# A two-pass row normalisation and a packed spectrum for v, in a 64-channel two-layer image kernel

## Chip, cores and metric

The kernel runs on one core of a Trainium2 chip, all in float32. The metric is the time of one execution on the device in microseconds (us), the median over several runs. The work is eight images of 64 x 256 x 256, one after the other in a loop over images; each engine (PE is TensorE, ACT ScalarE, DVE VectorE, POOL GpSimd, SP the queue that issues DMAs) has its own instruction stream, written out by hand, with semaphores between the streams.

## The reference, cut to what matters

Layer 0 is a convolutional block that the change does not touch. Layer 1 takes its result `x`, normalised per pair of channels, and computes the following, with E = 76, E4 = 4 E and P = 8 (8 x 8 patches); `v_a`, `qka` are absolute values, `v_p`, `qkp` the phase of v and the difference of the phases of q and k. The result is added to `x`.

```python
hidden = jnp.einsum('bchw,oc->bohw', x, w_hidden)
hdw = lax.conv_general_dilated(hidden, w_dw, window_strides=(1, 1), padding='SAME', dimension_numbers=('NCHW', 'OIHW', 'NCHW'), feature_group_count=E4)
q, k, v, v_value = jnp.split(hdw, 4, axis=1)
qf = jnp.fft.rfft2(_patch(q))
kf = jnp.fft.rfft2(_patch(k))
vf = jnp.fft.rfft2(_patch(v)) * fft_param
vf = _replace_denormals(vf)
qk = _replace_denormals(qf * kf)
...
out1 = jnp.fft.irfft2(lax.complex(v_a * jnp.cos(qkp), v_a * jnp.sin(qkp)), s=(P, P))
out2 = jnp.fft.irfft2(lax.complex(qka * jnp.cos(v_p), qka * jnp.sin(v_p)), s=(P, P))
out3 = jnp.fft.irfft2(lax.complex(qka * jnp.cos(qkp), qka * jnp.sin(qkp)), s=(P, P))
out1 = _layernorm(_unpatch(out1), ln1_w, ln1_b)
...
cat = jnp.concatenate([v_value * out1, v_value * out2, v_value * out3], axis=1)
return jnp.einsum('bchw,oc->bohw', cat, w_proj)
```

## The kernel before, in words

Layer 1 of an image is cut into 128 **units** (NSB): a row of patches (8 pixel rows) is four units (SBROW), and a unit is four blocks of 128 pixels, which gives tiles of 128 pixels x 304 channels, or of 108 frequencies x 304 (4 blocks x 76 channels). The units are software-pipelined over five steps. In step m each engine runs, in the order written in its function `layer1`, pieces of unit m (convolution, forward transform), of unit m-1 (denormal guard, products, norms), of unit m-2 (amplitudes, inverse transform, layer norm) and of units m-3 and m-4 (final normalisation, transposition, projection, residual). The first eight steps and the last ones are written out; the rest is a loop of eight steps.

- **PE**, step m: `conv` (the four blocks into PSUM banks 0 to 3), `transpose_cat` of unit m-3 in three pieces (banks 4, 0, 1; it waits for `cat_done`, and its second and third piece for the evacuation of the conv's banks 0 and 1), `idft` of m-2 (banks 5 to 7), `dft` of m (back into banks 0 to 3) and `project` of m-3.
- **ACT**, step m: `thresholds` (L898) of m-1, three tiny operations `rstds` (L905 to L909) of m-3, in three steps of four one piece of `normalise_rows` (L880), `copy_vv` (L918), `spectrum_squares` (L913) of m-1, four evacuations of the conv (`evacuate`, L890), three of the transposition (L941), `logs` (L928), the spectrum of q (L949 to L953), `deviation_squares` (L924), the spectrum of k (the same lines) and `roots` (L934) of m-1.
- **DVE**, step m: `spectra` (L1359 to L1370) of m-2, which waits for `roots`, `residual1` (L1441), `guard` (L1335) of m-1, `normalised` (L1430) of m-3, `crossed` (L1345 to L1351), `norms` (L1389, L1391), in every second step `next_stats` (L1162), `log_sums` (L1397), `deviations` (L1413, L1415) of m-2, `v_times_param` (L1380) of m, `gated` and `variances`.
- **POOL**, step m: `newton` (L1039, L1042, L1045) of m-3: it waits for `rstds`, and `normalised` waits for it.

`normalise_rows` turns the rows that SP has loaded (`xraw`: tap rows 0 and 1 on the two halves of the partitions, then tap row 2 on both halves, one of them shifted by one pixel) into `ynorm`, channel rows turned to columns (`p r w -> p w r`). A row of patches takes three operations: one over 128 partitions for the first plane, and two over 64 for the second plane, which have different column offsets. The next row of patches is normalised while the present one is computed; `yp_done` tells PE and SP that it is there. The first row of an image is normalised ahead of its first convolution.

The 8 x 8 transform is a matmul over 128 pixels. For q and k one matmul by `FC` gives real and imaginary parts packed in 128 rows, and `spectrum` takes them apart in four ACT operations. For v two matmuls by `FR` and `FI` give 108 rows each, and DVE's `v_times_param` reads both from PSUM.

Of the kernel before, what the change touches and what calls it, by code (L numbers as in the profile page):

```python
# [18 lines left out]
ACT = mybir.ActivationFunctionType  # L19
AX = mybir.AxisListType  # L20

C, H, W = 64, 256, 256
# [40 lines left out]
def build(nc, B, io, out):  # L63
    ctx = ExitStack()
    with ctx:
# [15 lines left out]
        AREA = 45400  # L81
# [34 lines left out]
        FR = sb("FR", [128, NR])  # L116
        FI = sb("FI", [128, NR])
# [36 lines left out]
        xraw = carve(128, 2 * P * W).rearrange("p (a r w) -> p a r w", a=2, w=W)  # L154
# [12 lines left out]
        lnn = carve(NR, 2 * SBN).rearrange("p (a n) -> p a n", a=2)  # L167
        lsum = carve(NR, SBN)
# [155 lines left out]
        USES = 7 * NSB  # L324
# [4 lines left out]

        conv_bank = (0, 1, 2, 3)  # L330
        dft_bank = (0, 1, 2, 3)
# [6 lines left out]
        def tuse(m, s, k):  # L338
            return 7 * m - 9 + k if s < NSB else 7 * NSB - 9 + 3 * (m - NSB) + k

        def use(m, s, k):
            return 4 * m + k if s < 3 else 7 * m - 6 + k
# [48 lines left out]
        def _(sp):  # L391
# [30 lines left out]
            with sp.Fori(0, B) as b:  # L422
# [126 lines left out]
        def _(pe):  # L549
# [18 lines left out]
            with pe.Fori(0, B) as b:  # L568
# [115 lines left out]
                def conv(n, t, row):  # L684
# [25 lines left out]
                def dft(n, t):  # L710

                    pe.wait_ge(hdw_done, b * 4 * NSB + 4 * n + 4)

                    for k, (matrix, part) in enumerate(((FC, 0), (FC, 1), (FR, 2), (FI, 2))):

                        if k < 2 and t >= 3:
                            pe.wait_ge(ft_done, b * EMPTIED + tout(n, t, k + 1) + 1)
                        cols_ = 128 if k < 2 else NR
                        mm(psum[0:cols_, dft_bank[k], 0:SBN], matrix[:, :], hdw[:, t % 4, :, part * E:part * E + E],  # L719
                           start=True, stop=True).then_inc(dft_done, 1)  # L720

                def transpose_cat(n, t, m, s):
# [3 lines left out]
                    for k, rows in enumerate(rows3):  # L726
# [5 lines left out]
                        if k >= 1 and s == NSB:  # L732
                            pe.wait_ge(ft_done, b * EMPTIED + out_(m - 1, s - 1, k - 1) + 1)
# [35 lines left out]
        def _(act):  # L769
            fn = nc.scalar.activation  # L770
            with act.Fori(0, B) as b:
# [101 lines left out]
                def normalise_rows(row, k, part):  # L873
# [5 lines left out]
                    p0, p1, a, w0 = ((0, 128, 0, 1), (0, 64, 1, 1), (64, 128, 1, 0))[part]  # L879
                    i = fn(ynorm[p0:p1, k, a, w0:w0 + W, :], xraw[p0:p1, a].rearrange("p r w -> p w r"),  # L880
# [659 lines left out]
```

## Time and profile before

| | |
|---|---|
| runs shown (three) | 26919.9, 26920.37, 26933.68 us; median 26920.37 |
| profiled execution | 26918.7 us, its span 26916.9 |
| busy over the span | PE 90%, DVE 85%, ACT 75%, POOL 20% |
| granted TensorE clock over the span | 0.966; 1.00 over 1300 to 3500 us (layer 1 of the first image) |
| busy in those 2200 us | PE 2135.76, DVE 1950.60, ACT 1854.60, POOL 477.71 |
| DMA queue | 21.7% of 16 engines' span, 51 GB/s |

Busy time counts what an engine runs. It does not tell which engine the others wait for: with four streams that hand each unit round several times, that has to be read from the waits of one step.

### The profile page before, as it was taken

The numbers are of one execution on the slowest core, as the hardware profiler recorded it, in microseconds if no ns is written. First come the engines' busy times: TensorE is split into PE (matmuls) and PEld (weight loads), VectorE is DVE, ScalarE is ACT, GpSimd is POOL, SyncE is SP. The second block draws the span as 40 slices with busy tenths as digits, with TensorE's granted clock in tenths as the row PEclk, the third lists the DMA queues.
The fourth block names the chain that finished last, engine by engine and source line by source line (L and its number), as shares of the span: only waits on it lengthen the run. The fifth ranks groups of instructions, "written<-read, shape, count | busy, mean of one in ns | idle before, by whom it ended". The sixth has DMA issues, their size and how long they took to land.

```text
span 26916.9 us, 372091 instructions
## 1 busy us (share of the span) xinstructions
PE 24291.5 (90%) x104762; PEld 15660.7 (58%) x104762; DVE 22746.5 (85%) x30521; ACT 20295.8 (75%) x32088; POOL 5503.8 (20%) x5124
## 2 busy tenths in 40 slices
PE   5799997999979999799997999979999799997999
PEld 2466654666446664466644666456664566645666
DVE  6788887888878888788887888878888788887888
ACT  3688866888668886688866888668886688866887
POOL 0222212222122221222212222122221222212222
PEclk9899998999989999899998999989999899998999
DMA  2222212222122221222213222132221322113221
GB/s 49 75 49 51 48 32 74 48 50 48 33 75 51 49 50 28 76 50 48 50 28 80 50 51 48 24 82 48 50 48 25 83 52 49 45 25 85 50 48 45
DMA packets 1187769, 1379.34 MB, mean 51 GB/s; under 512 B 52390, under 2 KB 1120530, under 8 KB 1121170
## 3 DMA queue, kind: packets, MB, share of 16 engines
q1 hardware_dynamic: 1187347, 1374.72, 21.7%
q8 instruction: 142, 2.33, 0.0%
q14 instruction: 280, 2.29, 0.0%
HBM read 1104.11 MB, written 270.34 MB: 51 GB/s over the span
## 4 chain that ended last, share of the span: by engine, by line
issue 33%; PE 29%; ACT 29%; POOL 2%; SPq 2%; DVE 2%; ACTq 1%; DMA 1%; POOLq 0%; DVEq 0%
ACT arena L880 11%; PE psum L681 6%; PE psum L682 6%; PE psum L702 6%; PE psum L739 4%; PE psum L719 3%; ACT arena L950 3%; ACT arena L898 3%; ACT arena L953 2%; ACT arena L952 2%; POOL arena L999 2%; PE psum L703 2%; ACT arena L890 2%; PE psum L748 1%; ACT arena L913 1%
## 5 line engine op out<-in xcount | busy, mean ns | idle before, releaser
L702 PE MATMUL psum<-WA,arena 128*128 128x304 f32 x24576 | 7078.8, 424 | 262.8 <-ACT arena L880 250.3
L702 PEld LDWEIGHTS psum<-WA,arena 128*128 128x128 f32 x24576 | 4593.4, 190 | 2148.5 <-issue 641.4
L1030 POOL TENSOR_SCALAR arena<-arena 128x12 f32<-128x12 f32 x1024 | 844.8, 825 | 13374.7 <-DVE arena L1422 13374.7
L880 ACT ACTIVATE arena<-arena,cols 64x2048 f32<-64x2048 f32 (+1 forms) x768 | 3094.7, 4031 | 168.7 <-DVE arena L1326 144.2
L1237 DVE SCALAR_TENSOR_TENSOR arena<-arena,tap_w 128x512 f32<-128x512 f32 x4096 | 3094.5, 756 | 145.4
L703 PE MATMUL psum<-WB,arena 128*128 128x304 f32 x8192 | 2767.2, 419 | 0.0
L739 PE MATMUL psum<-consts,arena 128*128 128x128 f32 (+1 forms) x12288 | 1819.0, 286 | 736.5 <-ACT arena L890 477.4
L913 ACT ACTIVATE arena<-arena 108x1824 f32<-108x1824 f32 x1024 | 1756.1, 1715 | 952.8 <-DVE arena L1335 952.8
L1045 POOL TENSOR_TENSOR arena<-arena 128x12 f32<-128x12 f32 x1024 | 2092.3, 2043 | 187.8 <-POOL arena L1042 187.8
L1335 DVE SCALAR_TENSOR_TENSOR arena<-arena 108x1824 f32<-108x1824 f32 x1024 | 2094.3, 2045 | 26.0 <-ACT arena L898 26.0
L949 ACT ACTIVATE arena<-psum 96x304 f32<-96x304 f32 x2048 | 860.2, 420 | 1659.3 <-PE psum L719 1633.9
L739 PEld LDWEIGHTS psum<-consts,arena 128*128 128x128 f32 (+1 forms) x12288 | 1274.4, 130 | 1424.8 <-ACT arena L890 737.8
L796 ACT ACTIVATE arena<-psum,cols 64x512 f32<-64x512 f32 (+1 forms) x3312 | 2078.3, 650 | 32.2
L681 PE MATMUL psum<-arena,GR 108*128 108x304 f32 x6144 | 2087.7, 421 | 0.0
L682 PE MATMUL psum<-arena,GI 108*128 108x304 f32 x6144 | 2076.0, 419 | 0.0
L703 PEld LDWEIGHTS psum<-WB,arena 128*128 128x128 f32 x8192 | 1558.5, 190 | 540.8 <-issue 2.4
L898 ACT ACTIVATE arena<-arena,cols 108x1824 f32<-108x1824 f32 x1024 | 1843.5, 1800 | 19.8 <-issue 18.9
L748 PE MATMUL psum<-arena,WP 128*64 128x256 f32 (+1 forms) x12288 | 1714.7, 397 | 5.4 <-ACT arena L941 5.4
L602 PE MATMUL psum<-arena,K 128*128 128x512 f32 x3840 | 1710.8, 591 | 0.0
L1413 DVE TENSOR_REDUCE arena<-psum 128x12 f32<-128x912 f32 x1024 | 1134.3, 1108 | 664.9 <-PE psum L682 659.7
L941 ACT ACTIVATE arena<-psum 128x512 f32<-128x512 f32 (+1 forms) x3072 | 1592.7, 621 | 80.8 <-PE psum L739 80.3
L1370 DVE SCALAR_TENSOR_TENSOR arena<-arena 108x608 f32<-108x608 f32 x2048 | 1543.2, 795 | 53.4 <-DVE arena L1364 21.6
(175 smaller groups left out, 44599.4 us busy)
## 6 DMA issues: line engine op xcount, KB each, us to landing
arena<-x_scratch SPq DMA_DIRECT2D x1016, 512.0 KB, 7.9
arena<-in_x SPq DMA_DIRECT2D x804, 512.0 KB, 6.4
x_scratch<-arena SPq DMA_DIRECT2D x256, 512.0 KB, 9.3
arena<-x_scratch SPq DMA_DIRECT2D x512, 256.0 KB, 3.9
out<-arena SPq DMA_DIRECT2D x512, 256.0 KB, 9.2
arena<-band_scratch SPq DMA_DIRECT2D x8, 1344.0 KB, 5.7
arena<-x_scratch SPq DMA_DIRECT2D x8, 448.0 KB, 4.7
band_scratch<-arena SPq DMA_DIRECT2D x1, 1344.0 KB, 4.9
```

The source lines that it names most:

```text
L681: mm(o, GR[:, :], z[:, 0, :], start=True, stop=False)
L682: mm(o, GI[:, :], z[:, 1, :], start=False, stop=True).then_inc(idft_done, 1)
L702: mm(o, pixels(q, slice(0, 128), 0, dx), WA[:, dx, :], start=(dx == 0), stop=False)
L703: mm(o, pixels(q, slice(0, 128), 1, 0), WB[:, 0, :], start=False, stop=False)
L739: last = nc.tensor.transpose(psum[0:rows, cat_bank[k], 128 * q:128 * q + 128], cat[:, t % 2, q, 128 * k:128 * k + rows], ident)
L796: i = fn(ring[64 * to:64 * to + 64, slot:slot + n, 2:2 + W], c1[half, r0_:r0_ + n, :], ACT.Silu, bias=b1[half])
L880: i = fn(ynorm[p0:p1, k, a, w0:w0 + W, :], xraw[p0:p1, a].rearrange("p r w -> p w r"), ACT.Identity, bias=shift[p0:p1], scale=cols[p0:p1, ...
L898: fn(over[:, :, :], spectra_vqk[:, t % 2], ACT.Relu, bias=edge_col[0:NR], scale=STEEP).then_inc(over_done, 1)
L913: fn(squares[:, :, :], spectra_vqk[:, t % 2], ACT.Square).then_inc(sq_done, 1)
L1045: tt(lnst[:, 7, :], lnst[:, 5, :], lnst[:, 3, :], ALU.mult).then_inc(lr_pool, 1)
L1237: i = v.scalar_tensor_tensor(o, rows, tap_w[:, k:k + 1], o, ALU.mult, ALU.add)
L1335: v.scalar_tensor_tensor(z, over.rearrange(flat), THR, z, ALU.subtract, ALU.min).then_inc(guard_done, 1)
```

## The change

Four things change. Tap row 2 gets a buffer of its own, `xlast`, with rows of 257 instead of 256, into which SP loads the lower half of the partitions one column later than the upper; `normalise_rows` then takes two operations over 128 partitions instead of three. The spectrum of v is made by one matmul by `FC` like those of q and k, and ACT takes it apart into SBUF (`vraw`), from where `v_times_param` reads. The spectra of q and k, in neighbouring banks, are taken apart together, by four operations of twice the width. And the order of pieces within a step changes on ACT and DVE. (Buffer sizes, semaphore counts and some memsets follow; they are left out here.)

```diff
-        dft_bank = (0, 1, 2, 3)
+        dft_bank = (1, 2, 3)
...
# SP, load_rows
-                        sp.dma_start(xraw[64 * half:64 * half + 64, a, top:P],
+                        rows = slice(64 * half, 64 * half + 64)
+                        to = xlast[rows, :, 1 - half:1 - half + W] if a else xraw[rows, top:P, :]
+                        sp.dma_start(to,
...
# PE, conv
-                        if t >= 1 and q < 2:
-                            pe.wait_ge(ft_done, b * EMPTIED + out_(n - 1, t - 1, q) + 1)
-                        if t >= 1 and q >= 2:
-                            pe.wait_ge(vft_done, b * NSB + n)
+                        if t >= 1 and q >= 1:
+                            pe.wait_ge(ft_done, b * EMPTIED + out_(n - 1, t - 1, min(q - 1, 1)) + 1)
# PE, dft
-                    for k, (matrix, part) in enumerate(((FC, 0), (FC, 1), (FR, 2), (FI, 2))):
-                        if k < 2 and t >= 3:
-                            pe.wait_ge(ft_done, b * EMPTIED + tout(n, t, k + 1) + 1)
+                    for k, part in enumerate((2, 0, 1)):
+                        if k == 0 and t >= 3:
+                            pe.wait_ge(ft_done, b * EMPTIED + tout(n, t, 2) + 1)
...
# ACT, normalise_rows
-                    p0, p1, a, w0 = ((0, 128, 0, 1), (0, 64, 1, 1), (64, 128, 1, 0))[part]
-                    i = fn(ynorm[p0:p1, k, a, w0:w0 + W, :], xraw[p0:p1, a].rearrange("p r w -> p w r"),
-                           ACT.Identity, bias=shift[p0:p1], scale=cols[p0:p1, 23:24])
+                    if part == 0:
+                        fn(ynorm[:, k, 0, 1:1 + W, :], xraw.rearrange("p r w -> p w r"), ACT.Identity, bias=shift,
+                           scale=cols[:, 23:24])
+                    else:
+                        fn(ynorm[:, k, 1, 0:1 + W, :], xlast.rearrange("p r w -> p w r"), ACT.Identity, bias=shift,
+                           scale=cols[:, 23:24]).then_inc(yp_done, 1)
# ACT, the spectra (parts holds the four operations of the old spectrum)
+                def spectrum_v(n, t):
+                    if t >= 1:
+                        act.wait_ge(vft_done, b * NSB + n)
+                    act.wait_ge(dft_done, b * USES + use(n, t, 0) + 1)
+                    parts(n, t, psum[:, dft_bank[0], 0:SBN], vraw[:, 0, :], vraw[:, 1, :])
+                def spectrum_qk(n, t):
+                    if t >= 2:
+                        act.wait_ge(prod_done, b * NSB + n - 1)
+                    act.wait_ge(dft_done, b * USES + use(n, t, 2) + 1)
+                    z = spec[:, t % 2].rearrange("p (c a) n -> p a c n", a=2)
+                    parts(n, t, psum[:, dft_bank[1]:dft_bank[2] + 1, 0:SBN], z[:, 0], z[:, 1])
# ACT, layer1
-                    if s % SBROW >= 1 and s < NSB - SBROW:
+                    if s % SBROW in (1, 2) and s < NSB - SBROW:
...
-                    if new:
-                        spectrum_squares(m - 1, s - 1)
...
                     if s >= 3:
                         transposed(m, s)
                     if new:
+                        spectrum_squares(m - 1, s - 1)
+                    if s < NSB:
+                        spectrum_v(m, s)
+                    if old:
+                        deviation_squares(m - 2, s - 2)
+                    if new:
                         logs(m - 1, s - 1)
                     if s < NSB:
-                        spectrum(m, s, 0)
-                    if old:
-                        deviation_squares(m - 2, s - 2)
-                    if s < NSB:
-                        spectrum(m, s, 1)
+                        spectrum_qk(m, s)
                     if new:
                         roots(m - 1, s - 1)
# DVE, v_times_param
-                    dve.wait_ge(dft_done, b * USES + use(n, t, 3) + 1)
+                    dve.wait_ge(ft_done, b * EMPTIED + out_(n, t, 0) + 1)
-                                    psum[0:NR, two_banks, 0:SBN].rearrange("p a (b e) -> p a b e", e=E),
+                                    vraw.rearrange("p a (b e) -> p (a b) e", e=E),
```

On PE, the end of a step in the loop, before: the last inverse-transform matmul, the four forward ones (L719) with two waits (the REGISTER_ALU rows), and the projection.

```order
L682 MATMUL psum<-arena,GI 128x304
L712 REGISTER_ALU
L717 REGISTER_ALU
L719 MATMUL psum<-arena,FC 128x304
L717 REGISTER_ALU
L719 MATMUL psum<-arena,FC 128x304
L719 MATMUL psum<-arena,FR 108x304
L719 MATMUL psum<-arena,FI 108x304
L748 MATMUL psum<-arena,WP 64x256 x6
```

The same place after the change.

```order
L686 MATMUL psum<-arena,GI 128x304
L714 REGISTER_ALU
L718 REGISTER_ALU
L719 MATMUL psum<-arena,FC 128x304 x3
L748 MATMUL psum<-arena,WP 64x256 x6
```

Three forward matmuls stand where four stood, and the first of them is now that of v.

On ACT, the second half of a step, before: from the last evacuation of the transposition (L941) over `logs` (L928) and the spectrum of q (L949 to L953) to `deviation_squares` (L924) and the spectrum of k.

```order
L941 ACTIVATE arena<-psum 48x512
L928 ACTIVATE arena<-arena 108x608
L946 REGISTER_ALU
L949 ACTIVATE arena<-psum 96x304
L950 ACTIVATE arena<-psum,cols 64x304
L952 ACTIVATE arena<-psum 12x304
L953 ACTIVATE arena<-psum 12x304
L924 ACTIVATE arena<-arena 128x912
L946 REGISTER_ALU
L949 ACTIVATE arena<-psum 96x304
L950 ACTIVATE arena<-psum,cols 64x304
L952 ACTIVATE arena<-psum 12x304
```

The same place after: L942 is the transposition's evacuation, L914 the squares, L945 to L949 the parts of a spectrum, L925 the deviations' squares and L929 the logs.

```order
L942 ACTIVATE arena<-psum 48x512
L914 ACTIVATE arena<-arena 108x1824
L954 REGISTER_ALU
L945 ACTIVATE arena<-psum 96x304
L946 ACTIVATE arena<-psum,cols 64x304
L948 ACTIVATE arena<-psum 12x304
L949 ACTIVATE arena<-psum 12x304
L925 ACTIVATE arena<-arena 128x912
L929 ACTIVATE arena<-arena 108x608
L960 REGISTER_ALU
L945 ACTIVATE arena<-psum 96x2x304
L946 ACTIVATE arena<-psum,cols 64x2x304
```

The squares have come in from ahead of the conv's evacuations, the spectrum of v stands where that of q stood, the logs have moved behind the deviations' squares, and q and k together stand last.

On DVE, the middle of a step without `next_stats`, before: `guard` (L1335), `normalised` (L1430), the products (L1345 to L1351), the norms (L1389, L1391), `log_sums` (L1397) and the deviations (L1413, L1415).

```order
L1335 SCALAR_TENSOR_TENSOR arena<-arena 108x1824
L1430 TENSOR_TENSOR arena<-arena 128x3x4x76
L1345 TENSOR_TENSOR arena<-arena 108x1216
L1350 TENSOR_TENSOR arena<-arena 108x304
L1351 TENSOR_TENSOR arena<-arena 108x304
L1389 TENSOR_TENSOR arena<-arena 108x912
L1391 TENSOR_TENSOR arena<-arena 108x304
L1397 TENSOR_TENSOR arena<-arena 108x304
L1410 REGISTER_ALU
L1413 TENSOR_REDUCE arena<-psum 128x12
L1415 SCALAR_TENSOR_TENSOR arena<-arena,psum 128x912
L1378 REGISTER_ALU
```

The same place after: L1434 is `normalised`, L1340 `guard`, L1350 to L1356 the products, L1417 and L1419 the deviations, L1393 and L1395 the norms.

```order
L1434 TENSOR_TENSOR arena<-arena 128x3x4x76
L1338 REGISTER_ALU
L1340 SCALAR_TENSOR_TENSOR arena<-arena 108x1824
L1350 TENSOR_TENSOR arena<-arena 108x1216
L1355 TENSOR_TENSOR arena<-arena 108x304
L1356 TENSOR_TENSOR arena<-arena 108x304
L1414 REGISTER_ALU
L1417 TENSOR_REDUCE arena<-psum 128x12
L1419 SCALAR_TENSOR_TENSOR arena<-arena,psum 128x912
L1393 TENSOR_TENSOR arena<-arena 108x912
L1395 TENSOR_TENSOR arena<-arena 108x304
L1383 REGISTER_ALU
```

`normalised` now stands ahead of `guard`, the norms stand behind the deviations, and `log_sums` has gone further down, behind `v_times_param` and `gated`. In a step with `next_stats` that operation stands between the products and the deviations.

## Rows read from the trace of the kernel before

**Rows 1.** DVE's timeline: `guard` in an image's first and last step.

```profile
1225.52 2.06 DVE L1335 SCALAR_TENSOR_TENSOR arena<-arena 108x1824 f32<-108x1824 f32 x1 [3.25 <-ACT arena L898]
...
3576.47 2.04 DVE L1335 SCALAR_TENSOR_TENSOR arena<-arena 108x1824 f32<-108x1824 f32 x1
```

**Rows 2.** ACT's timeline (start, us, operation, idle time before): one step without, one with a row pass.

```profile
2016.90 0.46 ACT L934 ACTIVATE arena<-arena 108x304 f32<-108x304 f32 x1
...
2034.97 0.46 ACT L934 ACTIVATE arena<-arena 108x304 f32<-108x304 f32 x1
...
2037.79 4.04 ACT L880 ACTIVATE arena<-arena,cols 128x2048 f32<-128x2048 f32 x1
...
2042.08 1.71 ACT L913 ACTIVATE arena<-arena 108x1824 f32<-108x1824 f32 x1
2043.82 1.37 ACT L890 ACTIVATE arena<-psum 128x304 f32<-128x304 f32 x4
...
2046.48 0.72 ACT L928 ACTIVATE arena<-arena 108x608 f32<-108x608 f32 x1
2049.01 0.42 ACT L949 ACTIVATE arena<-psum 96x304 f32<-96x304 f32 x1 [1.81 <-PE psum L719]
...
2050.83 0.96 ACT L924 ACTIVATE arena<-arena 128x912 f32<-128x912 f32 x1
...
2053.64 0.46 ACT L934 ACTIVATE arena<-arena 108x304 f32<-108x304 f32 x1
```

**Rows 3.** PE's timeline in the step with a row pass.

```profile
2044.30 1.09 PE L739 MATMUL psum<-consts,arena 128*128 128x128 f32 x8 [0.67 <-ACT arena L890]
...
2048.30 1.19 PE L719 MATMUL psum<-arena,FC 128*128 128x304 f32 x4
2049.32 0.68 PE L719 MATMUL psum<-arena,FR 128*108 128x304 f32 x2
```

**Rows 4.** DVE's timeline in the step with a row pass.

```profile
2039.38 2.05 DVE L1335 SCALAR_TENSOR_TENSOR arena<-arena 108x1824 f32<-108x1824 f32 x1
...
2042.56 1.42 DVE L1345 TENSOR_TENSOR arena<-arena 108x1216 f32<-108x1216 f32 x1
...
2044.79 1.10 DVE L1389 TENSOR_TENSOR arena<-arena 108x912 f32<-108x912 f32 x1
2045.92 0.47 DVE L1391 TENSOR_TENSOR arena<-arena 108x304 f32<-108x304 f32 x1
...
2048.50 1.11 DVE L1413 TENSOR_REDUCE arena<-psum 128x12 f32<-128x912 f32 x1 [0.79 <-PE psum L682]
...
2050.66 0.78 DVE L1380 TENSOR_TENSOR arena<-psum,param 108x608 f32<-108x608 f32 x1
```

**Rows 5.** POOL's timeline: the last operation of `newton` in that step.

```profile
2039.41 2.09 POOL L1045 TENSOR_TENSOR arena<-arena 128x12 f32<-128x12 f32 x1 [0.18 <-POOL arena L1042]
```

**Rows 6.** Timelines of POOL, DVE and PE in the last step of the loop.

```profile
3432.42 0.22 POOL L1045 TENSOR_TENSOR arena<-arena 128x12 f32<-128x12 f32 x1 [0.18 <-POOL arena L1042]
...
3432.84 1.11 DVE L1430 TENSOR_TENSOR arena<-arena 128x912 f32<-128x912 f32 x1 [0.71 <-POOL arena L1045]
...
3434.01 1.53 PE L739 MATMUL psum<-consts,arena 128*128 128x128 f32 x12 [1.27 <-DVE arena L1430]
...
3438.45 1.19 PE L719 MATMUL psum<-arena,FC 128*128 128x304 f32 x4
```

**Rows 7.** Groups by line and shape: ACT's evacuations, busy us and mean ns of one.

```profile
L949 ACT ACTIVATE arena<-psum 96x304 f32<-96x304 f32 x2048 | 860.2, 420 | 1659.3 <-PE psum L719 1633.9
...
L941 ACT ACTIVATE arena<-psum 48x512 f32<-48x512 f32 x1024 | 608.4, 594 | 6.6 <-PE psum L739 6.1
```

**Rows 8.** DVE's timeline: `next_stats`, in the step before.

```profile
2028.25 0.69 DVE L1162 BATCH_NORM_STATS2 stats<-arena 128x512 f32 x1
```

**Rows 9.** The page: the conv's first matmuls with their idle time, and the row loads.

```profile
L702 PE MATMUL psum<-WA,arena 128*128 128x304 f32 x24576 | 7078.8, 424 | 262.8 <-ACT arena L880 250.3
...
arena<-x_scratch SPq DMA_DIRECT2D x1016, 512.0 KB, 7.9
```

More of the change, by code:

```diff
@@ L80, in build @@
         WORK = 12612
-        AREA = 45400
+        AREA = 46016
         arena = sb("arena", [128, AREA])
@@ L115, in build @@
         FC = sb("FC", [128, 128])
-        FR = sb("FR", [128, NR])
-        FI = sb("FI", [128, NR])
         GR = sb("GR", [NR, 128])
@@ L167, in build @@
         lnn = carve(NR, 2 * SBN).rearrange("p (a n) -> p a n", a=2)
+        vraw = carve(NR, 2 * SBN).rearrange("p (a n) -> p a n", a=2)
         lsum = carve(NR, SBN)
@@ L323, in build @@
         N_CHUNKS = RP // 8
-        USES = 7 * NSB
+        USES = 6 * NSB
         EMPTIED = 5 * NSB
@@ L731, in transpose_cat @@
                             pe.wait_ge(hdw_done, b * 4 * NSB + 4 * m + k)
-                        if k >= 1 and s == NSB:
-                            pe.wait_ge(ft_done, b * EMPTIED + out_(m - 1, s - 1, k - 1) + 1)
+                        if k == 2 and s == NSB:
+                            pe.wait_ge(ft_done, b * EMPTIED + out_(m - 1, s - 1, 0) + 1)
                         if k >= 1 and s > NSB:
@@ L941, in transposed, with parts @@
                         fn(catT[0:rows, c, :], psum[0:rows, cat_bank[c], :], ACT.Copy).then_inc(ft_done, 1)
-                def spectrum(n, t, c):
-                    if t >= 2 and c == 0:
-                        act.wait_ge(prod_done, b * NSB + n - 1)
-                    act.wait_ge(dft_done, b * USES + use(n, t, c) + 1)
-                    z = psum[:, dft_bank[c], 0:SBN]
-                    re, im = spec[:, t % 2, 2 * c, :], spec[:, t % 2, 2 * c + 1, :]
+                def parts(n, t, z, re, im):
                     fn(re[0:MIR], z[0:MIR], ACT.Copy)
@@ L961, in layer1 @@
                     if s == 0:
-                        for part in range(3):
+                        for part in range(2):
                             normalise_rows(0, 0, part)
-                    if s % SBROW >= 1 and s < NSB - SBROW:
+                    if s % SBROW in (1, 2) and s < NSB - SBROW:
                         row = m // SBROW if isinstance(m, int) else g * 2 + (s % LBODY) // SBROW
@@ L1061, in _ @@
             for a in (GR, GI, param):
-                v.memset(a[:, :], 0.0)
-            for a in (FR, FI):
                 v.memset(a[:, :], 0.0)
@@ L1140, in _ @@
             for row, a_, ky, step, n_, kx in ROWS:
-                frequencies(FR, row, fr_in, a_, ky, step, n_, kx)
-                frequencies(FI, row, fi_in, a_, ky, step, n_, kx)
                 if row < MIR:
@@ L1448, in layer1 @@
                         residual1(m - 4, s - 4, (m - 4) // 8 + 1 if isinstance(m, int) else g + (s % LBODY >= 4))
-                    if 1 <= s < NSB + 1:
-                        guard(m - 1, s - 1)
                     if 3 <= s < NSB + 3:
@@ L1453, in layer1 @@
                     if 1 <= s < NSB + 1:
+                        guard(m - 1, s - 1)
+                    if 1 <= s < NSB + 1:
                         crossed(m - 1, s - 1)
-                        norms(m - 1, s - 1)
                     if s < NSB and s % 2 == 0:
@@ L1458, in layer1 @@
                         next_stats(chunk, s % 8 // 2, b * 512 + chunk * 32 + 544)
-                    if 1 <= s < NSB + 1:
-                        log_sums(m - 1, s - 1)
                     if 2 <= s < NSB + 2:
                         deviations(m - 2, s - 2)
+                    if 1 <= s < NSB + 1:
+                        norms(m - 1, s - 1)
                     if s < NSB:
@@ L1466, in layer1 @@
                         gated(m - 2, s - 2)
+                    if 1 <= s < NSB + 1:
+                        log_sums(m - 1, s - 1)
+                    if 2 <= s < NSB + 2:
                         variances(m - 2, s - 2)
```

23 lines of the change are left out of this document (10 added, 13 removed).

## The prediction

> **What bounds the kernel now.** I read in this order: how long a step of layer 1 takes, what ACT does in one step with and one without a row pass, and who ends the waits in it.
>
> First the step. `guard` runs once per step on DVE; its first and last start in an image are 2350.95 us apart, 127 steps [rows 1], so a step takes 18.51 us and eight images of 128 steps make some 18,950 of the 26,917 us. The rest is layer 0 and the start of each image, which the change touches in one place only.
>
> Then two steps on ACT, each counted from the end of `roots` (L934) [rows 2]. The step without a row pass takes 18.07 us (2016.90 to 2034.97), the one with a pass 18.67 (2034.97 to 2053.64). Three in four have a pass. ACT is not full: it sits 1.81 us before the first spectrum until PE has the transform. PE isn't either: in the step with a pass it sits 0.67 us before the second piece of the transposition until ACT's `evacuate` [rows 3]. So what bounds this step is a ring through both, which the reader can follow with a finger: end of `roots` 2035.43; row pass; copy; squares start 2042.08; evacuations 2043.82; PE goes on at 2044.30; forward transform 2048.30; spectra from 2049.01; `roots` ends 2054.10 [rows 2, 3]. Every microsecond on that ring is one per step, and work beside it is free.
>
> There is a second ring: `roots`, thresholds, the three tiny operations, POOL's `newton`, DVE's `normalised`, PE's first piece of the transposition, inverse and forward transform, spectra, `roots`. In the last step of the loop it is the one that closes last: PE waits 1.27 us for L1430 there [rows 6].
>
> **The change, part by part.** I rebuild both rings from the rows, in us after the end of `roots`, R.
>
> *PE.* The forward transforms of q and k start 2048.30 and those of v 2049.32 [rows 3], 0.51 each; one of four goes. That alone lowers what PE needs, from at most 18.07 to 17.56 in a step, but both rings turn on the first forward transform and not on the last, so this saving lies beside them.
>
> *Row pass.* An operation takes 4.04 us [rows 2]; a row of patches takes two for three, and one step in four loses its pass. The second one now has 2056 elements for 2048; it reads with a stride of 257 where it was 256. No row shows that stride; the bounds are 4.06 and, at the price of an operation on contiguous rows (1.71 for 1824 elements [rows 2]), 1.93. I take 4.06, since 4.04 for 2048 against 1.71 for 1824 says that the price is for leaving the line with each element, which 257 does as well. By the Trainium skill (Advanced Engine Details and Errata, SBUF Cachelines) an access that goes to another 16-byte line each time pays a penalty; by that rule 257 and 256 cost alike. SP's four loads of a row land after 7.9 us [rows 9] and are asked for at least two steps ahead of their use, some 37 us, so even pieces eight times as many stay hidden; without that cover a step would wait for them.
>
> *q and k in one go.* The four parts of a spectrum take 1.82 us (2049.01 to 2050.83 [rows 2]). Twice the width costs, by 594 ns for 512 columns against 420 for 304 [rows 7], 0.84 ns a column, 0.25 per part: 2.84 for the four. From below, 1.82 (a second bank for nothing); from above 3.64 (no gain from width). The slope is a row of the same engine reading the same memory, so I stay with 2.84, give or take 0.12.
>
> *Ring with a row pass, after.* R to where the squares stood is 6.65 (2035.43 to 2042.08); now the evacuations start there, as the squares have moved behind them into the 1.81 us that ACT waits anyway. Evacuation to PE 0.48, to the forward transform 4.00 (2044.30 to 2048.30): 11.13. Now DVE's order counts: the deviations start 0.20 later (2048.30 to 2048.50) and are through their two operations in 2.16 (2048.50 to 2050.66) [rows 4]; the norms, which stood ahead of them, stand behind: 1.13 and 0.47: 15.09. The logs wait for them: 0.03 and 0.72. (ACT alone would be there at 11.13 + 0.71 + 1.82 + 0.96 = 14.62, so DVE is later by 0.47.) Then q and k 2.84, and `roots` 0.46: **19.14**, for 18.67.
>
> *Ring without a row pass, after.* `newton` starts its last operation 3.98 after R (2039.41 [rows 5]). It lasts 2.09 there, and `guard` runs from 2039.38 for 2.05 on DVE [rows 4]: the two start and end together. In the last step of the loop the same operation, begun when `guard` was over, takes 0.22, and L1430 starts 0.42 after its start [rows 6]. So the 2.09 is time held up by `guard`, and with `normalised` ahead of `guard` it goes: `normalised` starts at 3.98 + 0.42 = 4.40. By the Trainium skill (SBUF — State Buffer, Who interferes with whom) a DVE instruction with two SBUF inputs contends with a GpSimd instruction that reads SBUF; this trace agrees, with 2.09 and 0.22. From L1430's start PE is 1.17 later in the transposition (3432.84 to 3434.01) and 4.44 later in the forward transform (3438.45) [rows 6]: 10.01. Then as above 0.20, 2.16, 1.60, 0.75, 2.84, 0.46: **18.02**. In every second step `next_stats` (0.69 [rows 8]) stands ahead of the deviations; normalise, guard and products end at 4.40 + 1.11 + 2.05 + 2.23 = 9.79 [rows 4, 6], so the deviations start at 10.48 for 10.21: 18.29.
>
> *What I count at nothing.* `log_sums` goes behind `v_times_param` and `gated` (0.78 [rows 4], and about 1.1 like L1430 [rows 6]) and is over some 2.4 us after the norms; the 0.75 and 2.84 of logs and q and k cover it, and without them `roots` would wait. The conv's second block waits for v's evacuation, its third and fourth for that of q and k, which ends 0.46 before R; behind it on PE stands the whole rest of the step. Two blocks must fit between there and 5.57. L702 has 6.91 us of busy time a step for three quarters of the block matmuls [rows 9], so two blocks are some 4.6, and the eight short ones behind them about one more: it fits by little, and what is missing would come on top. `vraw` is single: the next v waits for `v_times_param`, over a step earlier.
>
> *Sum.* Four steps before: 4 x 18.511 = 74.05. After: 2 x 19.14 + 18.02 + 18.29 = 74.59. That is 0.54 more, 256 times: +138. At the start of each image the convolution waits for the row passes, 250.3 us over eight images [rows 9]; one of three passes goes, 8 x 4.04: -32. The profiled execution took 26918.7 us, 1.7 less than the median of the runs shown, so 26918.7 + 106 = **27,025 us**, 0.4% more. In short: the squares leave the ring of the row pass (-1.74), but from the forward transform to the end of `roots` it is 8.01 for 5.80 (+2.21), in all steps, and only one step in four loses its pass.
>
> **The rivals.** A measurement of this kernel can tell about 0.2%, 54 us, from no change.
>
> *PE becomes the bound* (faster). If the waits on both rings were shorter than I read them, by over 0.5 us without and 1.6 with a pass, a step would take PE's 17.56: 0.95 less, 1024 times, and -32: 25,914. Against it: each piece of the rings is a wait that a row shows.
>
> *The odd stride frees the read* (faster). Then the second pass takes 1.93, its step is like those without (PE may go on at 7.13 - 2.11 = 5.02, before `normalised` lets it at 5.57), and four steps take 19.14 + 18.29 + 18.02 + 18.29 = 73.74: -79 and -32: 26,808. It decides when that pass falls below about 3 us. The rule on lines above speaks against it.
>
> *Waits overlap more than the sum says* (faster, or no change). A quarter of a microsecond less on each ring, in the wider evacuation (0.12) and in the hand-overs, gives 27,025 - 256 = 26,770.
>
> *POOL's 2.09 is its own* (slower). Then `normalised` starts at 6.11, 1.71 later, all four steps take about 19.7 to 20.0, and the time is about 28,200. Against it stands the 0.22.
>
> *The change doesn't take a pass off the ring*: where the row pass is hidden anyway. It isn't: 18.67 against 18.07.
>
> **How the numbers follow.** The two rings as summed: 0.60, with 26,890 to 27,160 of their own (0.13 us a step either way, from the evacuation's width and the hand-overs); of this 0.48 lies above +0.2% and 0.12 within. The odd stride 0.14, faster. Overlapping waits 0.16, of which 0.11 faster and 0.05 within. PE the bound 0.05, faster. POOL 0.05, slower. Together faster 0.30, same 0.17, slower 0.53. The range leaves out the two far cases and some of the tails: 26,750 to 27,260.
>
> **What would show it.** L880 twice per row with 4.0 us each and its sister line 4.06 (or 1.9). L1045's successor at 0.2 and not 2.1 us. The four parts of q and k at about 0.67, 0.77, 0.67, 0.67. PE waiting for `normalised` before the transposition in steps without a pass and for the evacuations in those with one, and ACT waiting for the norms before the logs. Steps of 19.1, 19.1, 18.0 and 18.3. If PE shows no wait at all, or the steps are under 18.4 on average, I am wrong, and the first place to look is the hand-over from DVE's norms to the logs.

## The result and the profile after

The changed kernel takes 26995.6 us (median of 10, 26973.8 to 27002.03) where the kernel before takes 26924.0 beside it (10, 26919.9 to 26933.68): a ratio of 1.0025, 95% interval 1.0015 to 1.0034. It is slower, by a quarter of a per cent. The profiled span went from 26916.9 to 26996.4 us, 79.5 more.

First the page, engines and one line of the DMA issues:

```profile
PE 23975.3 (89%) x102714; PEld 15261.9 (57%) x102714; DVE 22636.4 (84%) x30439; ACT 20350.2 (75%) x31832; POOL 2979.5 (11%) x5124
...
arena<-x_scratch SPq DMA_DIRECT2D x1016, 512.0 KB, 8.7
```

POOL has lost some 2,500 us of its 5,503.8 without losing an instruction. The row loads land in 8.7 us for 7.9 [rows 9].

One line of DVE, `guard` in the first image: count, shortest, median and longest duration, first and last start. 127 steps in 2366.7 us are 18.64 us a step, for 18.51 [rows 1]:

```profile
L1340 DVE SCALAR_TENSOR_TENSOR arena<-arena x128: 2050/2052/2057, 1220.4 to 3587.1; 108x1824 f32<-108x1824 f32 x128
```

Over all eight images the starts of `guard` give 116 us more in the steps (18918.4 us for 18802.8). Against that, the very first `guard` stands 5.1 us earlier, the way from an image's last `guard` to the first of the next is 4.0 us shorter, seven times (28.1 us), and the end behind the last `guard` is 2.9 us shorter. Together these are the 79.5 us of the span.

Then ACT's timeline, which answers to [rows 2]: the ends of `roots` (L935) cut it into steps, here one without a pass (with `next_stats` on DVE), then one with the first pass (L880), then the start of the second pass (L883).

```profile
2014.57 0.46 ACT L935 ACTIVATE arena<-arena 108x304 f32<-108x304 f32 x1
...
2032.65 0.46 ACT L935 ACTIVATE arena<-arena 108x304 f32<-108x304 f32 x1
...
2035.47 4.02 ACT L880 ACTIVATE arena<-arena,cols 128x2048 f32<-128x2048 f32 x1
2039.40 0.44 ACT L919 ACTIVATE arena<-arena 128x304 f32<-128x304 f32 x1
2039.86 1.37 ACT L891 ACTIVATE arena<-psum 128x304 f32<-128x304 f32 x4
...
2048.35 0.71 ACT L929 ACTIVATE arena<-arena 108x608 f32<-108x608 f32 x1 [0.51 <-DVE arena L1395]
2049.08 0.67 ACT L945 ACTIVATE arena<-psum 96x608 f32<-96x608 f32 x1
...
2051.92 0.46 ACT L935 ACTIVATE arena<-arena 108x304 f32<-108x304 f32 x1
...
2054.58 4.11 ACT L883 ACTIVATE arena<-arena,cols 128x2056 f32<-128x2056 f32 x1
...
2071.12 0.46 ACT L935 ACTIVATE arena<-arena 108x304 f32<-108x304 f32 x1
...
2088.99 0.46 ACT L935 ACTIVATE arena<-arena 108x304 f32<-108x304 f32 x1
...
2107.41 0.46 ACT L935 ACTIVATE arena<-arena 108x304 f32<-108x304 f32 x1
```

The steps are 18.08, 19.27, 19.20, 17.87 and 18.42 us; of the steps with `next_stats` and without a pass, every second one (one step in eight, and the loop has eight) takes 18.42 for 18.08. The two passes cost as much as ever, and the step with a pass has grown by 0.60 [rows 2]. The same stretch on PE (first the step without, then the one with a pass), on POOL (`newton`'s last operation) and on DVE (`normalised` and `guard`, then the pass step's deviations and norms), which answer to [rows 3 to 5]:

```profile
2020.43 1.53 PE L739 MATMUL psum<-consts,arena 128*128 128x128 f32 x12 [0.24 <-DVE arena L1434]
...
2024.87 1.70 PE L719 MATMUL psum<-arena,FC 128*128 128x304 f32 x6
...
2032.67 1.80 PE L704 MATMUL psum<-WA,arena 128*128 128x304 f32 x6 [0.23 <-ACT arena L949]
...
2040.34 1.09 PE L739 MATMUL psum<-consts,arena 128*128 128x128 f32 x8 [1.19 <-ACT arena L891]
...
2044.34 1.70 PE L719 MATMUL psum<-arena,FC 128*128 128x304 f32 x6
```

```profile
2019.02 0.21 POOL L1054 TENSOR_TENSOR arena<-arena 128x12 f32<-128x12 f32 x1 [0.18 <-POOL arena L1051]
```

```profile
2019.26 1.11 DVE L1434 TENSOR_TENSOR arena<-arena 128x912 f32<-128x912 f32 x1 [0.20 <-POOL arena L1054]
2020.29 2.05 DVE L1340 SCALAR_TENSOR_TENSOR arena<-arena 108x1824 f32<-108x1824 f32 x1
...
2044.54 1.11 DVE L1417 TENSOR_REDUCE arena<-psum 128x12 f32<-128x912 f32 x1 [1.70 <-PE psum L686]
...
2046.70 1.10 DVE L1393 TENSOR_TENSOR arena<-arena 108x912 f32<-108x912 f32 x1
2047.84 0.48 DVE L1395 TENSOR_TENSOR arena<-arena 108x304 f32<-108x304 f32 x1
```

Where there is no pass, PE waits for `normalised`, where there is one, for the evacuations; ACT waits for the norms before the logs. `newton` no longer runs beside `guard` and takes 0.21 us.

### The profile page after: what moved, and what is told of

The parts are those of the page before. It is cut to its first block, busy times and chain, and to the rows that moved or that the text cites. A ratio compares the mean times of both kernels' runs of the same rounds, so it can differ in the third digit from the quotient of the medians.

```text
span 26996.4 us, 365681 instructions
## 1 busy us (share of the span) xinstructions
PE 23975.3 (89%) x102714; PEld 15261.9 (57%) x102714; DVE 22636.4 (84%) x30439; ACT 20350.2 (75%) x31832; POOL 2979.5 (11%) x5124
## 3 DMA queue, kind: packets, MB, share of 16 engines
q14 instruction: 264, 2.16, 0.0%
## 4 chain that ended last, share of the span: by engine, by line
issue 32%; DVE 20%; ACT 20%; PE 18%; POOL 5%; SPq 2%; ACTq 1%; DMA 1%; POOLq 1%; DVEq 0%
ACT arena L899 4%; PE psum L686 4%; PE psum L685 4%; DVE arena L1419 4%; DVE arena L1417 4%; DVE arena L1393 4%; PE psum L739 4%; PE psum L704 3%; ACT arena L946 3%; ACT arena L949 3%; ACT arena L945 3%; ACT arena L883 2%; DVE arena L1340 2%; POOL arena L1008 2%; DVE arena L1395 2%
## 5 line engine op out<-in xcount | busy, mean ns | idle before, releaser
L704 PE MATMUL psum<-WA,arena 128*128 128x304 f32 x24576 | 7184.6, 428 | 327.5 <-ACT arena L883 229.3
L704 PEld LDWEIGHTS psum<-WA,arena 128*128 128x128 f32 x24576 | 4514.8, 190 | 2556.2 <-issue 623.1
L739 PE MATMUL psum<-consts,arena 128*128 128x128 f32 (+1 forms) x12288 | 1702.6, 283 | 1064.1 <-ACT arena L891 552.2
L891 ACT ACTIVATE arena<-psum 128x304 f32<-128x304 f32 x4096 | 1404.9, 429 | 1203.4 <-PE psum L709 1191.2
L1340 DVE SCALAR_TENSOR_TENSOR arena<-arena 108x1824 f32<-108x1824 f32 x1024 | 2101.2, 2052 | 31.8 <-ACT arena L899 31.8
L945 ACT ACTIVATE arena<-psum 96x304 f32<-96x304 f32 (+1 forms) x2048 | 1120.2, 547 | 1089.4 <-PE psum L719 1064.6
L1039 POOL TENSOR_SCALAR arena<-arena 128x12 f32<-128x12 f32 x1024 | 209.3, 204 | 14560.8 <-DVE arena L1426 14560.8
L1417 DVE TENSOR_REDUCE arena<-psum 128x12 f32<-128x912 f32 x1024 | 1129.8, 1103 | 818.4 <-PE psum L686 818.4
L914 ACT ACTIVATE arena<-arena 108x1824 f32<-108x1824 f32 x1024 | 1765.2, 1724 | 0.0
L719 PE MATMUL psum<-arena,FC 128*128 128x304 f32 x6144 | 1742.5, 419 | 19.9 <-ACT arena L891 19.9
L942 ACT ACTIVATE arena<-psum 128x512 f32<-128x512 f32 (+1 forms) x3072 | 1594.1, 606 | 151.9 <-PE psum L739 149.4
L1364 DVE TENSOR_TENSOR arena<-arena 108x608 f32<-108x608 f32 x1024 | 811.7, 793 | 1003.7 <-ACT arena L935 1003.7
```

Of the source, the lines that this page charges most:

```text
L704: mm(o, pixels(q, slice(0, 128), 0, dx), WA[:, dx, :], start=(dx == 0), stop=False)
L739: last = nc.tensor.transpose(psum[0:rows, cat_bank[k], 128 * q:128 * q + 128], cat[:, t % 2, q, 128 * k:128 * k + rows], ident)
L914: fn(squares[:, :, :], spectra_vqk[:, t % 2], ACT.Square).then_inc(sq_done, 1)
L945: fn(re[0:MIR], z[0:MIR], ACT.Copy)
L1340: v.scalar_tensor_tensor(z, over.rearrange(flat), THR, z, ALU.subtract, ALU.min).then_inc(guard_done, 1)
L1417: v.tensor_reduce(sums, o, AX.X, ALU.add).then_inc(sum_done, 1)
```

## The experiments

The theory is that of the prediction: a step ends with the later of two rings, one through the row pass and the evacuations, one through thresholds, `newton` and `normalised`. The rivals: the loads in more packets cost the time; the spectrum part saves and the row part loses; PE or ACT is bound by its total work. Each run is compared with the kernel before on the same chip. The step is the mean over the first image, from the first and last start of `guard`, as above.

| run | us | before | ratio, 95% interval | step, us |
|---|---|---|---|---|
| rows_only | 26753.3 | 26950.1 | 0.9927, 0.9914 to 0.9941 | 18.36 |
| spectrum_only | 27373.5 | 26950.1 | 1.0159, 1.0145 to 1.0172 | 18.95 |
| guard_first | 28878.0 | 26950.1 | 1.0715, 1.0699 to 1.0731 | 20.44 |
| qk_apart | 27827.4 | 26950.1 | 1.0326, 1.0310 to 1.0342 | 19.44 |
| rstds_ahead | 26844.2 | 26913.4 | 0.9973, 0.9963 to 0.9984 | 18.48 |
| quarters | 26418.9 | 26913.4 | 0.9817, 0.9804 to 0.9831 | 18.02 |
| quarters_rstds | 26002.6 | 26913.4 | 0.9662, 0.9649 to 0.9675 | 17.60 |
| squares_back | 32278.9 | 26913.4 | 1.1994, 1.1972 to 1.2016 | 23.80 |
| quarters_old_spectrum | 26517.3 | 26921.3 | 0.9849, 0.9836 to 0.9862 | 18.07 |
| old_spectrum_rstds | 26269.3 | 26921.3 | 0.9756, 0.9743 to 0.9770 | 17.84 |
| qk_ahead | 26020.0 | 26921.3 | 0.9665, 0.9652 to 0.9678 | 17.62 |

**The two parts apart.** rows_only is the kernel before with `xlast`, the shifted load and two passes of the diff, and nothing else of it:

```diff
-                    if s % SBROW >= 1 and s < NSB - SBROW:
+                    if s % SBROW in (1, 2) and s < NSB - SBROW:
```

> The kernel before with the row part of the change alone (third tap row loaded shifted, two row passes for three; spectra, orders and banks as before). Theory of the two rings: a step with a pass takes 18.67 us and one without 18.07 in the kernel before, and one step in four loses its pass: 256 x 0.60 = 154 us less, and 32 less at the starts of the images: 26918.7 - 186 = about 26,730 us. Rival (the loads in more and smaller packets cost what the change lost): no less than 26,919, or more.

The row part alone is a gain of 0.73%, and the loads, which land in 8.7 us here too, cost nothing that shows. spectrum_only is the other half: the changed kernel with `xraw`, its loads and the three passes of before.

```diff
-                    if s % SBROW in (1, 2) and s < NSB - SBROW:
+                    if s % SBROW >= 1 and s < NSB - SBROW:
```

> The changed kernel with three row passes and unshifted loads as before: the spectrum part and the orders alone. Theory of the two rings: steps with a pass take 19.24 us in the changed kernel and those without 17.9 to 18.2; a third step in four gets a pass, 256 x about 1.3 = 330 us more, and some 40 at the starts of the images: 26,996 + 370 = about 27,370 us, with steps of 19.2, 19.2, 19.2 and 17.9 to 18.2. Rival (the loads cost, and the spectrum saves its matmul): under 26,919. Rival (passes are beside the rings): 26,996.

The spectrum part and its orders, which this run does not tell apart, lose 1.59%. Gain and loss don't add up to the change: -0.73 and +1.59 would be +0.86, and the change is +0.25. That is what two rings do: in the changed kernel a step with a pass is 19.2 to 19.3 us and one without 17.9 to 18.4, where the difference was 0.60; taking a pass away is worth 0.73% in the old order and 1.34% (1.0159 less 1.0025) in the new.

**Pieces of the rings.** guard_first, on DVE:

```diff
-                        normalised(m - 3, s - 3)
                     if 1 <= s < NSB + 1:
                         guard(m - 1, s - 1)
+                    if 3 <= s < NSB + 3:
+                        normalised(m - 3, s - 3)
```

> The changed kernel with guard ahead of normalised on DVE, as before. Theory: newton's last operation on POOL runs beside guard again and takes 2.1 us for 0.21, normalised starts some 1.7 us later in every step, and the second ring becomes the longer one in all four steps, 17.9 to 18.2 + 1.7 = about 19.7: (19.7 - 18.62) x 1024 = 1,100 more, about 28,100 us. Rival (the order of these two is beside the path): 26,996. Rival (POOL's operation stays at 0.2 because something else ended its 2.1): about 27,400 at most, from guard's 2.05 ahead of normalised less the wait it stood in.

POOL's operation is at 2.09 us again, beside `guard`, and the shortest steps are the 19.7 that were expected. But the time went 780 us past the expectation. Here are that operation, then `roots` around two steps, and PE's transposition, the first pair of the inverse transform and the first forward transform in one step and in the next:

```profile
2030.14 2.09 POOL L1054 TENSOR_TENSOR arena<-arena 128x12 f32<-128x12 f32 x1 [0.18 <-POOL arena L1051]
```

```profile
2025.69 0.46 ACT L935 ACTIVATE arena<-arena 108x304 f32<-108x304 f32 x1
...
2047.11 0.46 ACT L935 ACTIVATE arena<-arena 108x304 f32<-108x304 f32 x1
...
2066.87 0.46 ACT L935 ACTIVATE arena<-arena 108x304 f32<-108x304 f32 x1
```

```profile
2013.67 1.53 PE L739 MATMUL psum<-consts,arena 128*128 128x128 f32 x12 [2.47 <-DVE arena L1434]
2015.03 0.68 PE L685 MATMUL psum<-arena,GR 108*128 108x304 f32 x2
...
2018.11 1.70 PE L719 MATMUL psum<-arena,FC 128*128 128x304 f32 x6
...
2033.43 2.82 PE L739 MATMUL psum<-consts,arena 128*128 128x128 f32 x12 [2.12 <-DVE arena L1434]
2036.04 1.09 PE L685 MATMUL psum<-arena,GR 108*128 108x304 f32 x2
...
2039.53 1.70 PE L719 MATMUL psum<-arena,FC 128*128 128x304 f32 x6
```

and windows of PE in the second (length, busy time, count, granted clock, DMA):

```profile
2032.00:2034.00 2.00, 0.57 (x3) 0.86 0.00 0
2034.00:2036.00 2.00, 2.00 (x11) 0.50 0.00 0
2036.00:2038.00 2.00, 2.00 (x9) 0.78 0.00 0
2038.00:2040.00 2.00, 2.00 (x9) 1.00 0.00 0
```

After the second wait PE had half its clock (1.2 for 2.4 GHz): from the start of the transposition to the forward transform it took 6.10 us for 4.44, and this lies on the ring. That step is 21.42 long (`roots` from 2025.69 to 2047.11), 1.67 more than the 19.75 of the steps at full clock, such as the 19.76 that follow. Some four steps in ten are such long ones, so the mean is 20.44. The order of the two lines is worth what was expected, 1.1 us a step, and 0.7 more through the clock. qk_apart evacuates q and k one after the other:

```diff
-                    parts(n, t, psum[:, dft_bank[1]:dft_bank[2] + 1, 0:SBN], z[:, 0], z[:, 1])
+                    for c in range(2):
+                        parts(n, t, psum[:, dft_bank[1 + c], 0:SBN], spec[:, t % 2, 2 * c, :],
+                              spec[:, t % 2, 2 * c + 1, :], c)
```

> The changed kernel with q and k evacuated one after the other, eight operations of 304 columns for four of 608. Theory: this evacuation lies on both rings, 8 x 0.455 = 3.64 us for the 2.86 of now, 0.78 more in every step: 1024 x 0.78 = 800 more, about 27,800 us, all four steps longer by the same. Rival (it is hidden behind PE's work): 26,996. Rival (only the steps without a pass turn on it): about 27,400.

0.80 us more in every step: this evacuation lies on both rings in its full length. squares_back puts the squares ahead of the evacuations again:

```diff
+                    if new:
+                        spectrum_squares(m - 1, s - 1)
                     if s < NSB:
                         for q in range(BLK):
                             evacuate(m, s, q)
                     if s >= 3:
                         transposed(m, s)
-                    if new:
-                        spectrum_squares(m - 1, s - 1)
```

> The changed kernel with the squares ahead of the evacuations again, as before the change. Theory: guard now stands behind normalised and ends 4.40 + 1.11 + 2.05 = 7.5 us after the end of roots; the squares wait for it and the evacuations for them, so evacuations start at 9.3 for 6.65 in a step with a pass and for 2.6 in one without, and the forward transform comes at 13.8 for 11.1 and 10.0: all four steps about 21.8, 26,996 + 1024 x 3.2 = about 30,250 us, more where PE, waiting 4 us in each step, falls to the lower clock. Rival (the squares fit into the wait that ACT has anyway): 26,996.

The direction and the wait are those expected, and so is the lower clock that the expectation left without a size: 23.8 us a step for 21.8. ACT's `roots`, squares and evacuations, then PE's second piece of the transposition, the next matmuls and the forward transform:

```profile
2011.12 0.46 ACT L935 ACTIVATE arena<-arena 108x304 f32<-108x304 f32 x1
...
2018.91 1.72 ACT L914 ACTIVATE arena<-arena 108x1824 f32<-108x1824 f32 x1 [4.70 <-DVE arena L1340]
2020.66 1.37 ACT L891 ACTIVATE arena<-psum 128x304 f32<-128x304 f32 x4
```

```profile
2021.14 1.97 PE L739 MATMUL psum<-consts,arena 128*128 128x128 f32 x8 [3.51 <-ACT arena L891]
2022.90 1.22 PE L685 MATMUL psum<-arena,GR 108*128 108x304 f32 x2
...
2027.58 1.70 PE L719 MATMUL psum<-arena,FC 128*128 128x304 f32 x6
```

The evacuations start 9.08 us after the end of `roots`, for 9.3 expected. The eight transpositions take 1.97 where they take 1.09 at full clock, and pairs of the inverse transform 1.22 where 0.68: PE again runs on the ring at the lower clock after its wait (0.88 on average from 1300 to 3500 us, 1.00 in the changed kernel). From these transpositions to the forward transform it takes 6.44 us for the 4.00 of the changed kernel. With the evacuations 0.22 early, that is the 2.2 by which this step, of 24.04 us (the next `roots` starts at 2035.16), is longer than expected.

**Shortening the rings.** rstds_ahead takes the second ring alone:

```diff
-                    if new:
-                        thresholds(m - 1, s - 1)
                     if 3 <= s < NSB + 3:
                         rstds(m - 3, s - 3)
+                    if new:
+                        thresholds(m - 1, s - 1)
```

> The changed kernel with the three tiny operations (rstds) ahead of the thresholds on ACT. Theory of the two rings: only the second ring (thresholds, tiny operations, newton, normalised) gets shorter, by the 1.71 us of the thresholds less what POOL and DVE then wait for; steps with a pass stay at 19.2 to 19.3, those without go from 17.87 to 18.22 down to what the next limit lets, at best PE's own 17.56: 512 x (0.1 to 0.5) = 50 to 260 us less, 26,740 to 26,945 us. Rival (one ring only, through the row pass and the evacuations): 26,996. Rival (the two steps without a pass are bounded by PE): 26,996 too, with PE showing no wait there.

```profile
2025.01 0.46 ACT L935 ACTIVATE arena<-arena 108x304 f32<-108x304 f32 x1
...
2044.30 0.46 ACT L935 ACTIVATE arena<-arena 108x304 f32<-108x304 f32 x1
...
2063.71 0.46 ACT L935 ACTIVATE arena<-arena 108x304 f32<-108x304 f32 x1
...
2081.27 0.46 ACT L935 ACTIVATE arena<-arena 108x304 f32<-108x304 f32 x1
...
2099.19 0.46 ACT L935 ACTIVATE arena<-arena 108x304 f32<-108x304 f32 x1
```

The steps without a pass went from 17.87 to 17.56 and from 18.42 to 17.92 (and from 18.08 to 17.76 four steps earlier); those with one stayed at 19.29 and 19.41: the second ring is a separate one. quarters takes the first alone: the two operations become four, of half the row each, one in each step.

```diff
-                    if s % SBROW in (1, 2) and s < NSB - SBROW:
+                    if s < NSB - SBROW:
...
+                    a, c0, c1 = ((0, 0, HW), (0, HW, W), (1, 0, HW), (1, HW, W + 1))[part]
+                    source = xlast if a else xraw
+                    i = fn(ynorm[:, k, a, c0 + 1 - a:c1 + 1 - a, :], source[:, :, c0:c1].rearrange("p r w -> p w r"),
```

> The changed kernel with the same two row passes cut into four halves of some 1,024 elements, one in each of the four steps. No work is taken away. Theory of the two rings: a half costs 2.0 us, so the ring with the pass is 19.24 - 2.0 = 17.2 in all four steps, below the second ring, and all steps take the second ring's 17.9 to 18.2: mean about 18.07 for 18.62, 1024 x 0.55 = 560 us less, about 26,435 us. Rival (ACT's total work is what counts): 26,996. Rival (each step has to pay its half): 19.24 and 17.9 averaged, 26,996 again or more by the fixed part of two more operations.

With no work taken away, the time is 2.1% less than that of the changed kernel (0.9817 for 1.0025 of the kernel before; 26,419 for 26,996 us): ACT's total work isn't the bound, the ring is. quarters_rstds has both edits, and on DVE

```diff
-                    if 2 <= s < NSB + 2:
-                        spectra(m - 2, s - 2)
                     if s >= 4:
                         residual1(m - 4, s - 4, (m - 4) // 8 + 1 if isinstance(m, int) else g + (s % LBODY >= 4))
+                    if 2 <= s < NSB + 2:
+                        spectra(m - 2, s - 2)
```

> quarters with the tiny operations ahead of the thresholds on ACT and residual1 ahead of the spectra's last operations on DVE: both rings shortened. Theory of the two rings: the ring with the pass 17.2, the second ring 18.0 - 1.7 = 16.3; PE's own work is the bound at last, 17.5 us a step: 1024 x (18.62 - 17.5) = 1,150 less, about 25,850 us, with hardly a wait on PE. Rival (a third ring, through spectra, residual1 and normalised on DVE or through roots and the spectra's start, closes at about 18): 26,400, as quarters.

It is faster than both kernels, by 3.4% than the one before. Lines of PE's transposition: first the changed kernel, 1300 to 3500 us, then quarters_rstds, 1300 to 3400 us (count, busy us and mean ns, idle before them and who ended it):

```profile
L739 PE MATMUL psum<-consts,arena 128*128 128x128 f32 (+1 forms) x1416 | 193.6, 280 | 103.3 <-ACT arena L891 68.0 <-DVE arena L1434 35.3
```

```profile
L739 PE MATMUL psum<-consts,arena 128*128 128x128 f32 (+1 forms) x1428 | 182.4, 277 | 3.4 <-DVE arena L1434 2.2 <-ACT arena L891 1.1
```

Both waits are gone, most steps take 17.56 us, and PE is busy for 2093.4 of the 2100 us. The expectation was 150 us too low. Over the eight images the step goes from 18.62 to 17.60, which is 1.02 and not 1.12, or some 100 us; and outside the steps, up to the first `guard` and from one image's last to the next one's first, the time grows by 35 us.

**What the spectrum part is worth then.** quarters_old_spectrum cuts the pass of rows_only as quarters does; old_spectrum_rstds adds the two moves of quarters_rstds.

> The kernel before with the row part of the change and its two passes cut into four halves, one in each step; spectra, orders and four forward transforms as before. Theory of the two rings: the kernel before takes 18.07 us in a step without a pass, so with no whole pass left all four steps take about 18.07, like quarters (18.02 with the spectrum part): 26,753 - (18.36 - 18.07) x 1024 = about 26,455 us; the spectrum part is then worth nothing or some 40 us. Rival (the fourth transform costs its 0.51 in each step here, PE being the bound): 26,419 + 520 = 26,940.

> quarters_old_spectrum with the two moves of quarters_rstds (tiny operations ahead of the thresholds, residual1 ahead of the spectra's last operations). Theory A (PE is the bound once the rings are short): PE's own work in a step of quarters_rstds is 17.56 with 0.18 of waiting in it, 17.38; a fourth transform adds 0.51: 17.9, 26,003 + 0.3 x 1024 = about 26,310 us, and that difference is what the spectrum part is worth. Theory B (in the old order the ring goes through guard, squares and evacuations, and the tiny operations are not on it): 18.07 again, about 26,455, as quarters_old_spectrum.

The first came 60 us above its expectation, at the expected step of 18.07. The second is at 17.84: theory A. With its rings short, the kernel is faster with the new spectrum and its orders than with the old (0.9662 for 0.9756 of the kernel before, some 250 us); with whole passes it was slower by about as much (1.0025 for 0.9927). The 0.24 us a step are half of what the fourth transform costs (0.51). Here are PE's pairs of matmuls at the end of the second and of the third block of the convolution, first in quarters_rstds, then in old_spectrum_rstds:

```profile
2011.38 0.68 PE L705 MATMUL psum<-WB,arena 128*128 128x304 f32 x2
...
2013.71 0.67 PE L705 MATMUL psum<-WB,arena 128*128 128x304 f32 x2
```

```profile
2012.26 0.68 PE L706 MATMUL psum<-WB,arena 128*128 128x304 f32 x2
...
2014.31 0.68 PE L706 MATMUL psum<-WB,arena 128*128 128x304 f32 x2
```

From pair to pair it is 2.33 us in the first and 2.05 in the second. The third block waits for the evacuation of q and k, and that takes back 0.28 of the 0.51; so 17.56 is not yet PE's work alone. qk_ahead is quarters_rstds with the evacuation of q and k ahead of the logs:

```diff
-                    if new:
-                        logs(m - 1, s - 1)
                     if s < NSB:
                         spectrum_qk(m, s)
+                    if new:
+                        logs(m - 1, s - 1)
# DVE
-                    if 1 <= s < NSB + 1:
-                        log_sums(m - 1, s - 1)
                     if 2 <= s < NSB + 2:
                         variances(m - 2, s - 2)
+                    if 1 <= s < NSB + 1:
+                        log_sums(m - 1, s - 1)
```

> quarters_rstds with the evacuation of q and k ahead of the logs on ACT (and variances ahead of log_sums on DVE, so that the former does not wait for the logs). In quarters_rstds PE starts the third block of the convolution 0.69 us after the last pair of matmuls where 0.51 is usual, just after q and k are evacuated. Theory: that 0.18 is the wait on q and k, and goes, if roots, now behind the logs, end no later: step 17.56 to about 17.4, 100 to 180 us less, 25,820 to 25,900. Rival (the log_sums come too late for roots and the ring through roots closes at more than 17.6): slower than 26,003.

Neither: no difference that can be told. In its trace the third block follows the second in the usual 0.51 us, but the transposition, 1.53 before, takes 1.80 in the same step: what was won at one place was lost at the next, and one step in eight takes 17.9 us for 17.6.

## Why the prediction was right

The direction and the time (27,025 for 26,996) were right, and so was the mechanism: two rings, of which the one with a pass grows and the one without hardly changes. The terms came out a little differently, and in part their errors cancel:

- **Ring with a pass**: 19.14 said, 19.27 measured from the end of `roots` at 2033.11 to that at 2052.38. To the evacuations 6.75 (6.65 said, the 0.10 lies at the copy), PE 0.48, forward transform 4.00, deviations 0.20 and 2.16, norms 1.62 (1.60), q and k 2.84. From the forward transform to the end of `roots` 8.04, for 8.01 said. That the norms stand on this ring is read from the timeline; no run moves them back ahead of the deviations.
- **Ring without a pass**: with `next_stats` 18.29 said, 18.08 and 18.42 measured, without it 18.02 said, 17.87 measured. In the first of these `normalised` starts 4.23 after `roots` for 4.40 said; the rest (1.17, 4.44) is as said. This term was mis-sized by 0.17: the 0.42 from POOL's operation to `normalised` was read in the loop's last step, and in an ordinary step it is 0.24 (2019.02 to 2019.26). In the 18.42, `normalised` starts 4.58 after `roots`; the prediction has no such step.
- **POOL**: 0.21 for 2.09, as said; guard_first brings the 2.09 back. That is the rule cited from the Trainium skill (SBUF — State Buffer, Who interferes with whom): a DVE instruction with two SBUF inputs contends with one on GpSimd that reads SBUF. Here the GpSimd operation takes ten times as long beside it.
- **Second pass**: 4.11 us at stride 257, 4.06 said; the rival of the odd stride is out. The rule cited from the Trainium skill (Advanced Engine Details and Errata, SBUF Cachelines) agrees: 2.00 ns an element at 257 and 1.96 at 256, where the squares on contiguous rows took 0.94 (1.71 us for 1824 [rows 2]).
- **q and k in one go**: 2.84 said, 2.84 measured.
- **PE's saving beside the rings**: PE waits 103.3 us at the transposition in 2200 us. The rival's 17.56 us a step came, but not in this kernel: it took quarters_rstds to get there.
- **"Fits by little"**: it doesn't quite; the third block waits 0.23 for q and k in the step with `next_stats`, before PE waits for `normalised` anyway.
- **The sum**: +138 in the steps and -32 at the images' starts said; 116 in the steps, -33 up to and between them and -3 at the end measured. That four steps come so near to the 74.59 said (74.42, or 74.76 with the long step) is in part luck: the steps with a pass are 0.06 to 0.13 longer than said, those without 0.15 to 0.21 shorter, and the long one 0.13 longer.

## What to carry to other kernels

Work that one engine does in some steps and not in others lengthens those steps, while the others have room for it: before it is made smaller it can be spread, and halves of the same passes, one per step, took 2.1% off the changed kernel, where the change itself had cost 0.25%. Two edits that lie on different rings don't add up, so measure them apart and together; the spectrum part with its orders was a loss of 1.0% beside whole passes and a gain of 0.9% once the rings were short. Order the rings first, then save work on the engine that has become the bound.

## What the runs showed of the hardware

TensorE's waits cost more than their length. In guard_first it waited 2.47 us and went on at full clock, one step later it waited 2.12 and then ran at a granted clock of 0.50 in the row from 2034 to 2036 us, 0.78 in the next and 1.00 again from 2038, which made the step 1.67 us longer. With waits of 3.5 us in each step (squares_back) the mean from 1300 to 3500 us was 0.88, with 0.9 us a step (the changed kernel) 1.00. What decides in which step it falls, these runs leave open. A half pass took more than half: 1,024 elements 2.26 us in quarters_rstds, for 4.02 of 2,048.

```profile
2014.89 2.26 ACT L881 ACTIVATE arena<-arena,cols 128x1024 f32<-128x1024 f32 x1
```
